# The mask of an attention block in two f32r parts, and three products moved ahead of a transpose

## The chip, the cores and the metric

The kernel runs on all eight cores of one Trainium2 chip. Each core computes the whole first layer for itself and then its own eighth of the pixels in the second layer. The cores do not talk to each other. The metric is device time in microseconds (us) of the slowest core; a median of several runs is given.

## The reference

The input x is 256 channels of 96 x 96 pixels. Layer 0 normalises it by groups, takes a frequency-filtered copy, and multiplies its own value projection by a mask:

```python
x = x + L0(_gn(x))        # mask and value projection
x = x + L1(_gn(x))        # deformable sampling: 4 heads, bilinear, softmax weights
...
# in L0:
FQ = freq_filter(fuse, 'high_pass')
fuse_Query = conv1x1(FQ, Wq, bq).reshape(B, C, H * W)
Fuse_Q_mask = max(fuse_Query.reshape(B * H, C * W), axis=0)
mask = (mask_KQ @ Fuse_Q_mask).reshape(B, C, H, W)    # mask_KQ comes out as ones
return fuse_Value + fuse_Value * mask
```

So per pixel the kernel needs the greatest query over groups of rows, that maximum spread back over the channels, and v * (1 + mask). After that comes x1 = x + v * (1 + mask), a second group normalisation over all of x1, and a gather of x1 at computed positions.

## The kernel before, in words

There are two blocks of code with a barrier between them. The first block (lines 338 to 710) loads x, takes statistics, projects v and analyses the low frequencies. The second block (lines 876 to 1455) has three parts.

**The loop of chunks.** The 9216 pixels are cut into 18 chunks of 512 columns. For chunk n, TensorE (PE) synthesises the low frequencies in `parts(n + 1)` (L1304: four f32r products of 512 columns), adds the mask to the psum of an older chunk in `spread(n - 4)` (L1344), computes queries in two halves (L1323: four plain f32 products of 256 columns in each half, which the trace shows as eight entries), and transposes x1 of a chunk five back in `turn(n - 5)` (L1358: eight f32 transposes). VectorE (DVE) takes the greatest queries (L979), multiplies v by 1 + mask (`product`, L1007) and takes statistics of x1 (L1014). ScalarE (ACT) squares, takes roots and copies what PE has transposed into a stage buffer (L1211), which the SP queue writes to a table in HBM (L893, L895). GpSimd (POOL) adds x and v to x1 (L932) and issues the loads of the synthesis basis (L233).

**The mask.** Three chunks make a round, and there are six rounds. At the end of a round DVE folds the maxima of its chunks (`fold`, L992 to L1001) and splits the result into parts whose sum has enough bits; `m_ready` tells PE. PE turns them with four transposes (`mask_turn`, L1332) into PSUM bank 5, ACT copies them out (`mask_out`, L1193), and `mask_ready` lets PE spread the round's three chunks with a constant matrix `pick`. In rounds 0 to 4 this stands inside the loop, where `mask_turn` comes between the two halves of the queries; in rounds 1 to 4 a `turn` of eight transposes stands between `mask_turn` and the next instruction that waits for `mask_ready` (L1290). In round 0 there is no such turn. Round 5 has its place behind the loop.

**Behind the loop.** PE turns x1 of chunk 13, then the mask of round 5, then half of x1 of chunk 14, then spreads chunks 15 to 17 into three banks, and turns the rest. DVE folds, takes statistics of chunk 13, then for chunks 15 to 17 multiplies (L1007) and, for 15 and 16, adds half of x1 itself (L1042); then the last statistics, the aggregate, a few tiny products with PE (L1394, L1398, L1407) and the index (L1086). POOL gathers (L947) once the index is there and all stores to the table have landed. The gather of 36 pieces fills the DMA engines from there nearly to the end.

All order is written out by hand; no planner moves anything. `pick` and the mask live in one tile, `pick_mask`, over all 128 partitions; its rows without a part are kept at zero, and the first block also uses the zeroed part for products that only keep PE at work (L643).

Of the kernel before, what the change touches and what calls it, by code (L numbers as in the profile page):

```python
# [17 lines left out]
F32 = mybir.dt.float32  # L18
# [9 lines left out]
P = 128  # L28
# [23 lines left out]
ROWS = 32  # L52
STACK = SPLITS * ROWS
BLOCKS = 8
CORES = 8
OWN = HW // CORES
OT = OWN // P
# [27 lines left out]
def shape_constants():  # L85

    freqs = range(-CUT, CUT)
    alone = [(a, b) for a in freqs for b in freqs if -CUT in (a, b)]
    pairs = [(a, b) for a in range(CUT) for b in range(-CUT + 1, CUT) if a > 0 or b > 0]
    yy, xx = np.divmod(np.arange(HW), W)  # L90
    n_a, n_p = len(alone), len(pairs)

    def phase(ab):
        return 2 * np.pi * ((ab[0] * yy + ab[1] * xx) % W) / W

    fns = [np.cos(phase(f)) for f in alone] + [np.sin(phase(f)) for f in alone]
    fns += [np.cos(phase(f)) for f in pairs] + [np.sin(phase(f)) for f in pairs] + [np.ones(HW)]
    n = len(fns)
    assert n <= ROWS
    basis = np.zeros((ROWS, HW))  # L100
    basis[:n] = fns
    b1, b2, b3 = split3(basis)


    ana = np.zeros((P, NT * STACK + P - STACK), np.uint16)
    ana[:, :NT * STACK] = np.stack([b1, b2, b3], 0).reshape(STACK, NT, P).transpose(2, 1, 0).reshape(P, NT * STACK)


    high = high_bits(basis)
    syn = np.concatenate([high, (basis - high).astype(np.float32), high])  # L110

    sel = np.zeros((STACK, 2, STACK), np.float32)
    for s in range(SPLITS):
        for to in range(3):
            for j in range(n):
                sel[s * ROWS + j, 0, to * ROWS + j] = 2.0 if 2 * n_a <= j < 2 * n_a + 2 * n_p else 1.0
            for j in range(n_a):
                sel[s * ROWS + j, 1, to * ROWS + n_a + j] = 1.0
                sel[s * ROWS + n_a + j, 1, to * ROWS + j] = -1.0
    group = np.zeros((P, P), np.float32)  # L120
    for c in range(P):
        group[c, c // PER_GROUP * PER_GROUP:(c // PER_GROUP + 1) * PER_GROUP] = 1.0 / PER_GROUP


    pick = np.zeros((P, 3, P), np.float32)
    for s in range(SPLITS):
        for t in range(3):
            for c in range(P):
                pick[s * BLOCKS + 3 * (3 * c + t) % BLOCKS, t, c] = 1.0
    return {  # L130
        "ana": ana, "syn": syn, "sel": sel, "group": group,
        "pick": bf16_bits(pick),
        "ident": np.eye(P, dtype=np.float32), "identb": bf16_bits(np.eye(P)), "identh": np.eye(P, dtype=np.float16),
    }

# [11 lines left out]
def build(nc, x, WqT, bq, WvT, bv, WpT, bp, own_grid, own_first, out):  # L147
# [8 lines left out]
    with ExitStack() as ctx:  # L156
# [47 lines left out]
        with ExitStack() as c0:  # L204
# [5 lines left out]
                pass  # L210
            v = sb0("v", [P, CB, HW])
            pick_mask = sb0("pick_mask", [P, CB * 2 * P])
            pick = pick_mask[:, 0:3 * P // 2].bitcast(BF16).rearrange("p (t c) -> p t c", t=3)
            mask = pick_mask[:, 3 * P // 2:(3 * P + CHUNK) // 2].bitcast(BF16)
            wq = sb0("wq", [P, CB, C])
            bqs = sb0("bqs", [P, C], BF16)
            ones = sb0("ones", [P, P], BF16)
# [17 lines left out]
            with ExitStack() as c1:  # L235
# [102 lines left out]
                with nc.Block(no_gpsimd_drain=True) as block:  # L338
                    @block.sync
                    def _(sp):  # L340
# [16 lines left out]
                        sp.dma_start(identb[:, :], k_["identb"].bitcast(BF16)).then_inc(late_landed, 16)  # L357
                        sp.dma_start(wq[:, :, :], WqT.rearrange("(t p) n -> p t n", p=P)).then_inc(late_landed, 16)
                        sp.dma_start(wp[:, :, :], WpT.rearrange("(t p) n -> p t n", p=P)).then_inc(late_landed, 16)
                        sp.dma_start(pick, k_["pick"].bitcast(BF16)).then_inc(late_landed, 16)  # L360
                        sp.dma_start(ident[:, :], k_["ident"]).then_inc(late_landed, 16)
                        sp.dma_start(own_at[:, :], own_first).then_inc(late_landed, 16)
                        sp.dma_start(sel, k_["sel"]).then_inc(sel_landed, 16)
                        sp.wait_ge(late_landed, 16 * 6)

                    @block.vector
                    def _(dve):
# [2 lines left out]
                        V.memset(column("eps"), EPS).then_inc(cst_ready, 1)  # L370
                        V.memset(ones[:, :], 1.0).then_inc(cst_ready, 1)
                        V.memset(bqs[:, :], 0.0).then_inc(cst_ready, 1)
                        V.memset(mask, 0.0).then_inc(cst_ready, 1)

                        def chunk_stats(t):

# [113 lines left out]
                    def _(pool):  # L490
# [39 lines left out]
                        for c in range(NCH):  # L530
# [7 lines left out]
                                            ALU.subtract).then_inc(ring_ready, 1)  # L538
                            if HIGHS <= c + AHEAD < NCH:
                                load_high(c + AHEAD)  # L540
                        pool.wait_ge(late_landed, 16 * 6)
                        for t in range(CB):
                            chain(G.tensor_scalar(wp[:, t, C:C + 2 * HEADS], wp[:, t, C:C + 2 * HEADS], W / (W - 1.0), 0.0, ALU.mult, ALU.add))
                        for n in range(2):
# [62 lines left out]
                    def _(pe):  # L607
# [32 lines left out]
                        def idle_turns(n):  # L640

                            for _ in range(n):
                                T.matmul(ps[:, 6, :], mask[:, 0:P], mask, start=True, stop=True)  # L643

                        pe.wait_ge(cst_ready, 5)
                        pe.wait_ge(stats_done, NCH - 4)
# [58 lines left out]
            with ExitStack() as c3:  # L705
# [17 lines left out]
                with ExitStack() as c2:  # L723
# [7 lines left out]
                    row_max = [sb2(f"row_max{i}", [P, 3, TPC, BLOCKS]) for i in range(2)]  # L731
                    bias_q = sb2("bias_q", [P, 2 * C])
                    m_f = sb2("m_f", [P, TPC, BLOCKS])
                    m_r = sb2("m_r", [P, TPC, BLOCKS])
                    m_p = sb2("m_p", [P, TPC, SPLITS, BLOCKS], BF16)

                coef_ready = sem("coef_ready")
                summed = sem("summed")
                stack_ready = sem("stack_ready")
# [136 lines left out]
                with nc.Block(no_gpsimd_drain=True) as block:  # L876
# [30 lines left out]
                    @block.gpsimd  # L907
                    def _(pool):
                        nc.gpsimd.memset(zeros, 0.0).then_inc(zeros_ready, 1)

                        def biased_grid():

# [39 lines left out]
                    def _(dve):  # L952
# [30 lines left out]
                        def fold(r):  # L983
# [11 lines left out]
                                                ALU.max).then_inc(m_folded, 1)  # L995
                                dve.wait_ge(m_folded, 4 * r + 2 * t)
                            link(dve, V.tensor_copy(m_p[:, :, 0, :], m_f[:, :, :]))
                            link(dve, V.tensor_tensor(m_r[:, :, :], m_f[:, :, :], m_p[:, :, 0, :], ALU.subtract))
                            link(dve, V.tensor_copy(m_p[:, :, 1, :], m_r[:, :, :]))
                            link(dve, V.tensor_tensor(m_f[:, :, :], m_r[:, :, :], m_p[:, :, 1, :], ALU.subtract))  # L1000
                            V.tensor_copy(m_p[:, :, 2, :], m_f[:, :, :]).then_inc(m_ready, 1)  # L1001

                        def product(n):

# [167 lines left out]
                    def _(act):  # L1172
# [17 lines left out]
                        def mask_out(r):  # L1190

                            act.wait_ge(m_turned, r + 1)
                            S.copy(mask[0:SPLITS * BLOCKS, :], ps[0:SPLITS * BLOCKS, 5, 0:CHUNK // 2].bitcast(BF16)) \  # L1193
                                .then_inc(mask_ready, 1)

                        def fill(n):
# [89 lines left out]
                    def _(pe):  # L1286
# [40 lines left out]
                        def mask_turn(r):  # L1327

                            pe.wait_ge(m_ready, r + 1)
                            o = ps[0:SPLITS * BLOCKS, 5, 0:CHUNK // 2].bitcast(BF16)  # L1330
                            for i in range(TPC):
                                m = T.transpose(o[:, i * P:(i + 1) * P], m_p[:, i, :, :].rearrange("p s b -> p (s b)"), identb[:, :])  # L1332
                            m.then_inc(m_turned, 1)

                        def spread(n):

                            pe.wait_ge(mask_ready, n // 3 + 1)
                            if n >= NCH - LAG:
                                pe.wait_ge(s2_ready, 2 * NCH)
                            elif n >= 2:  # L1340
                                pe.wait_ge(stage_ready, 2 * (n - 2) + 2)
                            elif n == 1:
                                pe.wait_ge(y_ready, 1)
                            T.matmul(ps[:, spread_bank(n), :], pick[:, n % 3, :], mask, start=True, stop=True).then_inc(mask_psum, 1)  # L1344

                        def turn(n, halves=(0, 1)):

# [35 lines left out]
                            queries(n, 1)  # L1383
                        turn(NCH - LAG - 1)
                        mask_turn(ROUNDS - 1)
                        turn(NCH - LAG, (0,))
                        for n in range(NCH - LAG + 1, NCH):
                            spread(n)
                        turn(NCH - LAG, (1,))
                        for n in range(NCH - LAG + 1, NCH):  # L1390
                            turn(n)

# [108 lines left out]
```

## Time and profile before

| | |
|---|---|
| three timed runs | 330.98, 333.86 and 342.32 us, median 333.86 |
| the profiled execution's own time | 331.17 us |
| its span on the slowest core (core 6) | 329.4 us (all cores: 325.2 to 329.4) |
| PE busy | 264.7 us, 80% |
| DVE busy | 256.3 us, 78% |
| ACT busy | 204.9 us, 62% |
| POOL busy | 148.3 us, 45% |

The span runs from the first to the last instruction of a core; about 1.8 us lie around it. A row of the chain of waits is a piece of the work that ended last: its start, its length and what it was. A row of the timeline is a run of like instructions of one engine; in brackets stands how long the engine sat idle before it, and what ended that. The granted clock is a share of TensorE's full 2.4 GHz, so 0.50 is 1.2 GHz. Starts of matmuls are measured, their ends are modelled.

### The profile page before, as it was taken

What the parts mean: (1) busy time and instruction counts of PE and PEld (TensorE: products, weight loads), DVE (VectorE), ACT (ScalarE), POOL (GpSimd) and SP (SyncE); (2) the same over time, 40 slices, a digit from 0 to 9 for tenths busy, and PEclk for the clock granted to TensorE, in tenths of its full rate; (3) what the DMA queues carried; (4) which work ended last, traced back from release to release, by engine and by line L of the source; (5) the groups of instructions that cost most, each with busy time, mean ns of one, the idle gap of its engine ahead of it and who ended that gap; (6) DMA issues with size and microseconds to landing.
All of it is one profiled execution on the core that took longest, in us unless ns stands there. A gap on an engine that the chain in (4) does not pass through costs nothing.

```text
span 329.4 us, 4458 instructions; the slowest of 8 cores (325.2 to 329.4 us)
## 1 busy us (share of the span) xinstructions
PE 264.7 (80%) x1413; PEld 204.2 (62%) x1413; DVE 256.3 (78%) x518; ACT 204.9 (62%) x366; POOL 148.3 (45%) x145
## 2 busy tenths in 40 slices
PE   0045988969997987999999999998555789778595
PEld 0012656847776654878888878887345569557384
DVE  2669999999997774476999989998885369765553
ACT  3543559799986837598898989985232283543400
POOL 6995335644432001113463736456433656656300
PEclk9997899999999995899999999999755559997969
DMA  6999394322210103110678787867894999999951
GB/s 162 301 339 330 115 279 109 96 65 67 64 34 9 42 0 91 30 48 0 173 208 206 218 215 213 229 212 241 267 308 123 280 315 318 328 313 330 288 193 34
DMA packets 35605, 59.21 MB, mean 180 GB/s; under 512 B 3355, under 2 KB 25662, under 8 KB 35454
## 3 DMA queue, kind: packets, MB, share of 16 engines
q1 hardware_dynamic: 26366, 32.84, 31.3%
q0 software_dynamic: 9216, 26.09, 29.3%
q8 instruction: 12, 0.20, 0.3%
q14 instruction: 11, 0.09, 0.1%
HBM read 38.66 MB, written 20.25 MB: 179 GB/s over the span
## 4 chain that ended last, share of the span: by engine, by line
PE 36%; DMA 16%; DVE 6%; issue 2%; POOL 2%; ACT 1%; DVEq 0%; POOLq 0%; ACTq 0%
PE ps L1323 19%; DMA v<-table,index 9%; DMA xs<-table,index 7%; PE ps L1304 6%; PE ps L1358 4%; PE ps L1429 2%; POOL v L947 2%; DVE stats L1014 1%; PE ps L1344 1%; DVE v L1007 1%; PE ps L1454 1%; PE ps L1290 1%; PE ps L1332 1%; PE ps L1455 0%; DVE xs L1042 0%
## 5 line engine op out<-in xcount | busy, mean ns | idle before, releaser
L1323 PE MATMUL ps<-wq,s_ring 128*128 128x256 f32 x288 | 69.8, 388 | 0.1
L932 POOL TENSOR_TENSOR xs<-xs,v 128x512 f32<-128x512 f32 x34 | 43.7, 1305 | 46.7 <-DVE v L1007 46.5
L1323 PEld LDWEIGHTS ps<-wq,s_ring 128*128 128x128 f32 x288 | 55.5, 196 | 8.2 <-issue 1.2
L574 ACT ACTIVATE a_ring<-xs,small 128x768 f32<-128x768 f32 x48 | 47.1, 1023 | 5.9 <-DVE mns L420 2.2
L1264 ACT ACTIVATE stage<-ident,weights 128x128 f32<-128x128 f32 x63 | 19.4, 387 | 22.1 <-PE ps L1455 20.4
L381 DVE BATCH_NORM_STATS2 stats<-xs 128x6 f32<-128x512 f32 x36 | 22.3, 680 | 11.2 <-DMA xs<-in_x_dram 11.2
L971 DVE TENSOR_TENSOR s_ring<-sq_ring,ps 128x512 f32<-128x512 f32 x36 | 24.1, 682 | 8.3 <-ACT ps L1182 7.3
L643 PE MATMUL ps<-pick_mask 128*128 128x512 bf16 x37 | 12.6, 494 | 20.8 <-DMA group<-const_group 20.8
L979 DVE TENSOR_REDUCE row_max<-ps 128x16 f32<-128x512 f32 x36 | 24.6, 684 | 5.9 <-PE ps L1323 5.9
L947 POOL DMA_INDIRECT v<-table,index x18 | 18.5, 1029 | 18.7 <-DVE index L1086 9.4
L581 ACT ACTIVATE v<-ps,small 128x512 f32<-128x512 f32 x36 | 22.7, 682 | 6.3 <-PE ps L636 6.2
L1304 PE MATMUL ps<-syn_ring,stack 96*128 96x512 f32 x72 | 24.7, 468 | 2.3 <-DVE s_ring L971 1.2
L1211 ACT COPY stage<-ps 128x512 f32<-128x512 f32 x36 | 20.4, 576 | 9.5 <-PE ps L1358 9.5
L1181 ACT ACTIVATE sq_ring<-ps 128x512 f32<-128x512 f32 x36 | 21.4, 595 | 7.8 <-PE ps L1304 7.7
L1007 DVE SCALAR_TENSOR_TENSOR v<-ps,v 128x1024 f32<-128x1024 f32 x18 | 22.0, 1221 | 4.6 <-PE ps L1344 4.6
L1429 PE MATMUL ps<-xs,stage 128*128 128x256 f32 x64 | 19.6, 447 | 7.1 <-DMA xs<-table,index 7.1
L947 POOL DMA_INDIRECT xs<-table,index x18 | 18.5, 1029 | 13.2 <-DMA xs<-table,index 9.2
L1358 PE MATMUL ps<-ident,xs 128*128 128x128 f32 x144 | 21.5, 296 | 3.3 <-POOL xs L932 3.3
L1188 ACT ACTIVATE s_ring<-s_ring 128x512 f32<-128x512 f32 x36 | 22.6, 629 | 2.4 <-DVE s_ring L971 2.4
L415 DVE TENSOR_REDUCE mxs<-a_ring 128x1 f32<-128x768 f32 x24 | 22.5, 939 | 0.2
L420 DVE TENSOR_REDUCE mns<-a_ring 128x1 f32<-128x768 f32 x24 | 22.5, 937 | 0.0
L233 POOL DMA_DIRECT2D syn_ring<-const_syn x18 | 9.5, 527 | 28.6 <-PE ps L1304 21.3
(173 smaller groups left out, 601.9 us busy)
## 6 DMA issues: line engine op xcount, KB each, us to landing
table<-stage SPq DMA_DIRECT2D x72, 256.0 KB, 3.7
xs<-in_x_dram SPq DMA_DIRECT2D x11, 768.0 KB, 15.6
syn_ring<-const_syn POOLq DMA_DIRECT2D x18, 192.0 KB, 4.6
syn_ring<-in_x_dram POOLq DMA_DIRECT2D x8, 256.0 KB, 3.0
ana<-const_ana SPq DMA_DIRECT2D x1, 1736.0 KB, 8.4
high_ring<-in_x_dram POOLq DMA_DIRECT2D x6, 256.0 KB, 3.0
out_dram<-own SPq DMA_DIRECT2D x9, 128.0 KB, 9.2
xs<-in_x_dram SPq DMA_DIRECT2D x1, 512.0 KB, 17.3
```

The costliest lines, as they stand in the source:

```text
L574: S.activation(a_ring[i % RING][:, :], xs[:, t, j * QCH:(j + 1) * QCH], ACT.Abs, scale=column(scale)[:, t:t + 1], bias=column(bias)[:, t:t ...
L581: S.activation(v[:, ob, c * CHUNK:(c + 1) * CHUNK], ps[:, v_bank(CB * c + ob), :], ACT.Identity, bias=column("bvp")[:, ob:ob + 1]).then_in ...
L932: nc.gpsimd.tensor_tensor(xs[:, cb, here], xs[:, cb, here], v[:, cb, here], ALU.add) \
L947: nc.gpsimd.indirect_dma_start(places[a], None, table, bass.IndirectOffsetOnAxis(ap=index[:, t, k:k + 1], axis=0)) \
L971: V.tensor_tensor(s2_ring[n % 2][cb][:, :], sq_ring[cb][:, :], ps[:, 2 * cb + 1, :], ALU.add).then_inc(s2_ready, 1)
L979: V.tensor_reduce(row_max[n // 3 % 2][:, n % 3, 2 * h:2 * h + 2, :], ps[:, 4 + h, :].rearrange("p (t g r) -> p t r g", t=2, r=BLOCKS), AX_ ...
L1007: V.scalar_tensor_tensor(v[:, :, columns(n)], both, 1.0, v[:, :, columns(n)], ALU.add, ALU.mult).then_inc(y_ready, 1)
L1188: S.activation(s2_ring[n % 2][cb][:, :], s2_ring[n % 2][cb][:, :], ACT.Sqrt).then_inc(root_ready, 1)
L1304: m = T.matmul(ps[:, 2 * cb + i, :], stack[:, i, cb * P:(cb + 1) * P], syn_ring[n % 2][0:STACK, :], start=True, stop=True)
L1323: m = T.matmul(o, s2_ring[n % 2][kb][:, i * P:(i + 1) * P], wq[:, kb, :], start=False, stop=kb == CB - 1, skip_group_check=True)
L1358: m = T.transpose(ps[:, 6 + h, a * C + cb * P:a * C + (cb + 1) * P], xs[:, cb, at:at + P], ident[:, :])
L1429: m = T.matmul(ps[:, PE_SUM[t % 2], 0:C], diag[t % DIAGS][n], places[place_of(t, k)][:, q * C:(q + 1) * C], start=n == 0, stop=n == NP - 1)
```

## The change

DVE writes two f32r parts (m_p 0 is m_f rounded to f32r, m_p 1 what is left) where it wrote three bf16 parts. The four transposes of a round are f32 with the f32 identity; the copy to SBUF takes 16 rows of 512 f32 words in place of 24 rows of 512 bf16. The product that spreads has 16 rows of f32r in both operands in place of 128 rows of bf16. `pick` becomes f32r, has a tile of its own, and is loaded on the POOL queue at the head of the second block, in place of the SP queue in the first. Behind the loop, the spreads of chunks 15 to 17 stand ahead of the whole turn of chunk 14.

```diff
+MASK_SPLITS = 2
...
-    pick = np.zeros((P, 3, P), np.float32)
-    for s in range(SPLITS):
+    pick = np.zeros((MASK_SPLITS * BLOCKS, 3, P), np.float32)
+    for s in range(MASK_SPLITS):
...
-        "pick": bf16_bits(pick),
+        "pick": pick,
...
-                        sp.dma_start(pick, k_["pick"].bitcast(BF16)).then_inc(late_landed, 16)
...
-                    m_r = sb2("m_r", [P, TPC, BLOCKS])
-                    m_p = sb2("m_p", [P, TPC, SPLITS, BLOCKS], BF16)
+                    m_p = sb2("m_p", [P, TPC, MASK_SPLITS, BLOCKS], F32R)
+                    mask = sb2("mask", [MASK_SPLITS * BLOCKS, CHUNK], F32R)
+                    pick = sb2("pick", [MASK_SPLITS * BLOCKS, 3, P], F32R)
...
                         nc.gpsimd.memset(zeros, 0.0).then_inc(zeros_ready, 1)
+                        nc.gpsimd.dma_start(pick[:, :, :], k_["pick"]).then_inc(pick_landed, 16)
...
                             link(dve, V.tensor_copy(m_p[:, :, 0, :], m_f[:, :, :]))
-                            link(dve, V.tensor_tensor(m_r[:, :, :], m_f[:, :, :], m_p[:, :, 0, :], ALU.subtract))
-                            link(dve, V.tensor_copy(m_p[:, :, 1, :], m_r[:, :, :]))
-                            link(dve, V.tensor_tensor(m_f[:, :, :], m_r[:, :, :], m_p[:, :, 1, :], ALU.subtract))
-                            V.tensor_copy(m_p[:, :, 2, :], m_f[:, :, :]).then_inc(m_ready, 1)
+                            V.tensor_tensor(m_p[:, :, 1, :], m_f[:, :, :], m_p[:, :, 0, :].bitcast(F32), ALU.subtract) \
+                                .then_inc(m_ready, 1)
...
-                            S.copy(mask[0:SPLITS * BLOCKS, :], ps[0:SPLITS * BLOCKS, 5, 0:CHUNK // 2].bitcast(BF16)) \
+                            S.copy(mask[:, :], ps[0:MASK_SPLITS * BLOCKS, 5, :]) \
                                 .then_inc(mask_ready, 1)
...
-                            o = ps[0:SPLITS * BLOCKS, 5, 0:CHUNK // 2].bitcast(BF16)
+                            o = ps[0:MASK_SPLITS * BLOCKS, 5, :]
                             for i in range(TPC):
-                                m = T.transpose(o[:, i * P:(i + 1) * P], m_p[:, i, :, :].rearrange("p s b -> p (s b)"), identb[:, :])
+                                m = T.transpose(o[:, i * P:(i + 1) * P], m_p[:, i, :, :].rearrange("p s b -> p (s b)").bitcast(F32), ident[:, :])
...
-                            T.matmul(ps[:, spread_bank(n), :], pick[:, n % 3, :], mask, start=True, stop=True).then_inc(mask_psum, 1)
+                            T.matmul(ps[:, spread_bank(n), :], pick[:, n % 3, :], mask[:, :], start=True, stop=True).then_inc(mask_psum, 1)
...
                         mask_turn(ROUNDS - 1)
-                        turn(NCH - LAG, (0,))
                         for n in range(NCH - LAG + 1, NCH):
                             spread(n)
-                        turn(NCH - LAG, (1,))
+                        turn(NCH - LAG)
                         for n in range(NCH - LAG + 1, NCH):
                             turn(n)
```

On TensorE behind the loop, the order before was this (L1358 is `turn`, L1332 `mask_turn`, L1344 `spread`):

```order
L1358 MATMUL ps<-ident,xs 128x128 x8
L1332 MATMUL ps<-identb,m_p 24x128 x4
L1358 MATMUL ps<-ident,xs 128x128 x4
L1344 MATMUL ps<-pick_mask 128x512 x3
L1358 MATMUL ps<-ident,xs 128x128 x28
L1394 MATMUL ps<-small,group 128x2
```

In the changed kernel the same place reads as follows (`turn` is now L1360, `spread` L1346):

```order
L1360 MATMUL ps<-ident,xs 128x128 x8
L1332 MATMUL ps<-ident,m_p 16x128 x4
L1346 MATMUL ps<-mask,pick 128x512 x3
L1360 MATMUL ps<-ident,xs 128x128 x32
L1395 MATMUL ps<-small,group 128x2
```

The four transposes of half a chunk have gone from ahead of the three spreads to behind them.

On VectorE the last fold before (L992, L994 fold; L997 to L1001 split; L1014 is the statistics that follow):

```order
L994 TENSOR_TENSOR m_f<-m_f,row_max 128x4x6
L997 CAST m_p<-m_f 128x4x8
L998 TENSOR_TENSOR m_r<-m_f,m_p 128x32
L999 CAST m_p<-m_r 128x4x8
L1000 TENSOR_TENSOR m_f<-m_r,m_p 128x32
L1001 CAST m_p<-m_f 128x4x8
L1014 BN_STATS stats<-xs 128x6 x2
L1007 SCALAR_TENSOR_TENSOR v<-ps,v 128x2x512
```

And now:

```order
L996 TENSOR_TENSOR m_f<-m_f,row_max 128x4x6
L999 CAST m_p<-m_f 128x4x8
L1000 TENSOR_TENSOR m_p<-m_f,m_p 128x4x8
L1014 BN_STATS stats<-xs 128x6 x2
L1007 SCALAR_TENSOR_TENSOR v<-ps,v 128x2x512
```

Three small instructions are gone from between the fold and the signal to TensorE, in this round as in the other five.

## Rows read from the trace of the kernel before

**Rows 1.** Stretches, core 6: length; busy PE, PEld, DVE, ACT, POOL; clock, DMA, GB/s.
```profile
148.00:222.00 74.00, 73.80 (x391) 61.10 (x392) 66.60 (x125) 66.17 (x129) 36.64 (x37) 1.00 0.69 186
...
233.00:235.00 2.00, 2.00 (x8) 1.15 (x8) 1.31 (x3) 1.06 (x2) 0.00 (x0) 0.50 0.54 182
```

**Rows 2.** Chain of waits in the loop (start, length, what), round 1.
```profile
161.36 0.23 PE ps L1344
161.59 1.73 PE ps L1323 x8
163.32 0.32 PE ps L1332 x4
163.64 1.04 PE ps L1358 x8
...
166.63 0.93 PE ps L1304 x4
...
169.52 0.87 PE ps L1358 x8
```

**Rows 3.** The same chain at round 0, without a turn.
```profile
147.21 0.34 PE ps L1332 x4
...
148.20 0.39 PE ps L1290
```

**Rows 4.** Weight loads by line and shape, 148.6 to 222: busy, mean ns, idle before.
```profile
L1304 PEld LDWEIGHTS ps<-syn_ring,stack 96*128 96x128 f32 x52 | 9.9, 189 | 1.8
L1344 PEld LDWEIGHTS ps<-pick_mask 128*128 128x128 bf16 x13 | 1.3, 97 | 3.6 <-issue 3.6
```

**Rows 5.** Timeline of PE, narrow windows: the first transposes behind a mask turn.
```profile
163.57 0.33 PE L1358 MATMUL ps<-ident,xs 128*128 128x128 f32 x1
...
163.74 0.38 PE L1358 MATMUL ps<-ident,xs 128*128 128x128 f32 x2
```

**Rows 6.** Chain of waits behind the loop.
```profile
231.57 0.20 DVE m_r L998
...
232.24 0.19 DVE m_p L1001
...
232.47 0.39 PE ps L1332 x4
...
234.29 1.23 DVE v L1007
```

**Rows 7.** Timeline behind the loop: ACT, weight loads, PE.
```profile
232.90 0.57 ACT L1193 COPY pick_mask<-ps 24x512 bf16<-24x512 bf16 x1 [2.57 <-PE ps L1332]
...
233.53 0.25 PEld L1344 LDWEIGHTS ps<-pick_mask 128*128 128x128 bf16 x2
233.62 1.49 PE L1344 MATMUL ps<-pick_mask 128*128 128x512 bf16 x3
```

**Rows 8.** Timeline of PE at the head of the block, at half clock.
```profile
123.99 1.19 PE L1304 MATMUL ps<-syn_ring,stack 96*128 96x512 f32 x2 [1.06 <-DVE stack L962]
...
124.55 1.05 PE L1304 MATMUL ps<-syn_ring,stack 96*128 96x512 f32 x2
```

**Rows 9.** Timeline of PE on core 1: the last mask turn.
```profile
232.54 0.60 PE L1332 MATMUL ps<-identb,m_p 128*24 128x128 bf16 x4 [2.81 <-DVE m_p L1001]
```

**Rows 10.** Timeline of the SP queue: first store of chunk 14 and last store.
```profile
234.48 0.36 SPq L893 DMA_DIRECT2D table<-stage  x1
...
245.16 0.51 SPq L895 DMA_DIRECT2D table<-stage  x1
```

**Rows 11.** The table's instructions from 243 to 252: landing of its last stores.
```profile
DMA to landing us min/median/max: 4.1/4.5/5.4
```

**Rows 12.** Timeline of DVE and POOL: the first index and the first gather.
```profile
250.16 0.17 DVE L1086 TENSOR_SCALAR index<-row 128x4 uint32<-128x4 f32 x1
...
251.20 1.35 POOL L947 DMA_INDIRECT v<-table,index  x1 [9.39 <-DVE index L1086]
```

**Rows 13.** Timeline of POOL at the head of the block.
```profile
126.33 0.51 POOL L233 DMA_DIRECT2D syn_ring<-const_syn  x1 [4.78 <-PE ps L1304]
```

More of the change, by code:

```diff
@@ L212, in build @@
             pick_mask = sb0("pick_mask", [P, CB * 2 * P])
-            pick = pick_mask[:, 0:3 * P // 2].bitcast(BF16).rearrange("p (t c) -> p t c", t=3)
-            mask = pick_mask[:, 3 * P // 2:(3 * P + CHUNK) // 2].bitcast(BF16)
+            still = pick_mask[:, 3 * P // 2:(3 * P + CHUNK) // 2].bitcast(BF16)
             wq = sb0("wq", [P, CB, C])
@@ L363, in _ @@
                         sp.dma_start(sel, k_["sel"]).then_inc(sel_landed, 16)
-                        sp.wait_ge(late_landed, 16 * 6)
+                        sp.wait_ge(late_landed, 16 * 5)
                     @block.vector
@@ L372, in _ @@
                         V.memset(bqs[:, :], 0.0).then_inc(cst_ready, 1)
-                        V.memset(mask, 0.0).then_inc(cst_ready, 1)
+                        V.memset(still, 0.0).then_inc(cst_ready, 1)
                         def chunk_stats(t):
@@ L540, in _ @@
                                 load_high(c + AHEAD)
-                        pool.wait_ge(late_landed, 16 * 6)
+                        pool.wait_ge(late_landed, 16 * 5)
                         for t in range(CB):
@@ L642, in idle_turns @@
                             for _ in range(n):
-                                T.matmul(ps[:, 6, :], mask[:, 0:P], mask, start=True, stop=True)
+                                T.matmul(ps[:, 6, :], still[:, 0:P], still, start=True, stop=True)
                         pe.wait_ge(cst_ready, 5)
@@ L733, in build @@
                     m_f = sb2("m_f", [P, TPC, BLOCKS])
-                    m_r = sb2("m_r", [P, TPC, BLOCKS])
-                    m_p = sb2("m_p", [P, TPC, SPLITS, BLOCKS], BF16)
+                    m_p = sb2("m_p", [P, TPC, MASK_SPLITS, BLOCKS], F32R)
+                    mask = sb2("mask", [MASK_SPLITS * BLOCKS, CHUNK], F32R)
+                    pick = sb2("pick", [MASK_SPLITS * BLOCKS, 3, P], F32R)
+                pick_landed = sem("pick_landed")
                 coef_ready = sem("coef_ready")
@@ L1337, in spread @@
                             pe.wait_ge(mask_ready, n // 3 + 1)
+                            if n == 0:
+                                pe.wait_ge(pick_landed, 16)
                             if n >= NCH - LAG:
```

## The prediction

> **What bounds the kernel now.** I read the stretches first, then the chain of waits, then single places in the timeline.
>
> The stretches [rows 1] show the loop as TensorE's: from 148 to 222 us PE is busy for 73.80 of 74.00 us at full granted clock, while DVE is busy for 66.60. The chain of waits agrees: in round 1 it holds nothing but PE [rows 2], one spread of 0.23 us, eight query entries of 1.73, four mask transposes of 0.32, eight turns of x1 and four synthesis products of 0.93. So in the loop a nanosecond on PE counts in full, and a nanosecond saved on DVE counts nothing.
>
> Behind the loop it is the other way round. PE waits for DVE's last part of the mask (2.8 us idle [rows 9]), and the chain [rows 6] goes through the split on DVE, PE's mask turn from 232.47, ACT's copy, the spread, and from 234.29 a run of DVE work that has no gap up to the aggregate. The index ends at 250.33 and POOL starts the first gather 0.87 us later [rows 12]. The gather is limited by its transfers, so what is gained or lost before it moves the end by as much.
>
> I take everything against the profiled execution's own 331.17 us (span 329.4). The median of the three timed runs is 333.86, and another run of the same code took 330.98, so the profiled one is near the low end of what this kernel does.
>
> **The change, part by part.**
>
> *Spreads in the loop.* Fifteen spreads (chunks 0 to 14) stand in the loop. A bf16 spread costs 0.23 us, an f32r product of the same 512 columns 0.93 / 4 = 0.233 [rows 2]; the bare product costs nothing more. But the weights are now f32: loads of 128 f32r columns take 189 ns, of the bf16 pick 97 [rows 4], and of the 13 pick loads in that stretch PEld sat idle 3.6 us before them, so they are not loaded ahead. What an exposed f32 load costs shows behind the mask turn [rows 5]: the second transpose starts 0.17 us after the first, where they follow at 0.87 / 8 = 0.109 [rows 2], so 0.06 more. I take 0.06 for each of the 13 and nothing for the two behind other work: **+0.8 us**. Bounds: 0.1 (15 x 0.007, all hidden), and 2.5 (13 x 0.19, the whole load exposed).
>
> The Trainium skill (TensorE: Matmul & The Clock Gate, section Weight-path perf modes — Fast Weight Load (FWL) and DoubleRow) speaks against this part: fast weight load needs 128 weights and an input that is not FP32, so pick would lose it. The trace agrees so far as bf16 loads take half the time of f32 ones. By the same page's columns / 1.2, a load without it is an estimate of 107 ns, which over 13 spreads would make this term 1.4 us.
>
> *Mask turns in the loop, rounds 1 to 4.* Four bf16 transposes take 0.32 us up to the turn of x1, and the first step of that turn takes 0.17 [rows 2, 5]. In f32 each takes 0.109, so four take 0.44, and 0.11 to 0.17 follows: 0.55 to 0.66 in place of 0.49. I take +0.11, with 0.06 and 0.17 as the bounds. The mask is also 0.2 us later (0.60 in place of 0.39 for the four until the last one's end: three steps of 0.109 and one latency of 0.27), but ACT's copy of 0.57 still ends within the eight transposes that follow, as those are pushed back by 0.11 and take 1.04 [rows 2, 7]. Four rounds: **+0.45** (0.25 to 0.7).
>
> *Round 0.* No turn covers the copy there, and the chain runs mask turn, copy, L1290 [rows 3]. An earlier `m_ready` wins nothing, since PE's eight query entries are just ending. The 0.2 us counts: **+0.2** (0.1 to 0.3).
>
> *DVE in the loop.* Three links of 0.22 us are gone from each of five folds, 3.3 us. PE never waits for them there [rows 1, 2], so **0**; if PE's cover were gone they would be worth up to that.
>
> *Behind the loop.* Now `m_ready` comes at the end of what is L998 today, the second of five links: 231.57 + 0.19 = 231.76 in place of 232.42 [rows 6], 0.66 us earlier. PE starts at 231.81. At full clock the f32 turn needs 0.60, to 232.41 (0.39 before). The copy is the same 512 columns, 0.57, starting 0.04 later: mask ready at 233.03, against 233.48. Today the pick load starts 0.05 behind that and the spread at 233.62, held up by 0.09 through the half turn of chunk 14 [rows 7]; that wait goes, so the spread could start at 233.08. At half clock (0.50 granted, 1.2 GHz, after PE had been idle [rows 1]) an exposed f32r load costs the difference of the first step, 124.55 - 123.99 = 0.56, and a plain step, 512 / 1.2 = 0.43 [rows 8], 0.13. The spread's result then comes 0.54 - 0.13 = **0.41 us earlier**. From there DVE's run moves as a whole, and so does POOL, which adds x1 behind it.
>
> The bounds: 0.7 earlier, if PE idles so much shorter that the clock stays up (a spread is 0.43 - 0.23 = 0.20 shorter, its exposed load 0.07); 0.2 later, if PE is at half clock already in the mask turn, as on core 1, where four bf16 transposes took 0.60 in place of 0.39 [rows 6, 9] and f32 ones would take up to 2 x 0.60.
>
> *Stores of chunk 14.* The first half's turn moves behind three spreads of 0.43, so its stores are issued near 236.1 in place of 234.48 [rows 10] (233.08, three spreads, four transposes of 2 x 0.109 with a latency, a copy of 0.57). SP had a gap there; the second half comes within 0.3 us of where it was. Four issues fit before the next at about 238.3. The last is issued at 245.16 and landings take 4.1 to 5.4 us [rows 10, 11], so the table is complete just before the index at 250.33. That is thin; see the rivals.
>
> *`pick` on POOL.* One more issue of about 0.5 us, in a stretch of 4.78 us in which POOL waits for PE [rows 13]; the first spread is 25 us later. SP loses one issue in the first block that nobody waits for on its own. **0**.
>
> Sum: 0.8 + 0.45 + 0.2 - 0.41 = +1.0. That gives 331.17 + 1.0 = **332.2 us**. With all bounds: -0.2 to +3.7, so 330.9 to 334.9.
>
> **The rivals.**
>
> 1. *The loads hide and the clock holds.* The f32r pick load slips under the product before it and the shorter idle time keeps PE at full clock: 0.1 + 0.25 + 0.2 - 0.7 = -0.15, 331.0 us. For it: in the synthesis products the same load hides in every step but the first. Against it: the pick load waits for a semaphore, and the one today does not hide. Chance 0.22.
> 2. *The stores become what the gather waits for.* Chunk 14's late half pushes the queue; the table lands when it did, while the index is 0.41 earlier, and the tail's gain is lost: 332.6 us. It decides if the last landing is later than the index. Chance 0.10.
> 3. *DVE bounds the loop after all.* Then 6 x 0.66 = 4.0 us come off and PE's additions hide: 327.2 us. For it: DVE's 66.60 of 74. Against it: no DVE piece in the loop's chain. Chance 0.04.
> 4. *The other side: f32r of 16 rows runs like plain f32.* Plain f32 makes two entries of each product, 256 columns in 0.43 us (1.73 / 4 [rows 2]). A spread of 512 columns would cost 0.86, 0.64 more; 15 of them 9.6 us, five mask turns in two passes 2.2, and the tail 3 x 0.43 - 0.66 = 0.6: 343.6 us, slower by over 2%. The point that decides is whether L1346 shows one entry or two. Against it: the synthesis products are declared as the same type and show one entry of 0.233 each. Chance 0.04.
>
> **How the numbers follow.** My forecast has a chance of 0.60. The predicted time is its sum, 332.2 us. The range starts at 329.9, rival 1 less what runs of the same code differ downwards (a few tenths), with rival 3 left out; it ends at 335.2, my upper bound of 334.9 and a few tenths for the run, with rival 4 left out. About 2% of the time, 6.7 us, is what a measurement can tell from no change. Only rival 4 lies beyond it; with scatter of the kind between 330.98 and 333.86, slower gets 0.05. Nothing I can name gains over 2%: 0.03. The rest is 0.92.
>
> **What would show it.** In the changed profile L1346 should have 18 entries, and the step from it to L1323 in the loop should be near 0.29 us. L1332's four entries should step by 0.109. From the end of the last fold's split to DVE's product of chunk 15 it is 234.29 - 232.42 = 1.87 us today; that should be 1.87 + 0.66 - 0.41 = 2.12. The loop's fourteen steps should be longer by about 1.4 us in all. Wrong would be: a loop of the same length (then rival 1), a gather that starts over 0.9 us behind the index (rival 2), or PE waiting in the loop (rival 3).

## The result, and the profile after

| | before | after |
|---|---|---|
| runs side by side, median of four | 338.09 us | 342.98 us |
| ratio after / before, 95% interval | | 1.0146 [1.0076, 1.0215] |
| profiled execution | 331.17 us | 336.36 us |
| its span on the slowest core | 329.4 us (core 6) | 334.4 us (core 1) |
| mean span of the eight cores | 327.4 us | 332.0 us |

Runs in which a die had a lower clock than the other stay out of the ratio, here and below, and stretches are read from cores without it; the two runs of the changed kernel that are left took 336.36 and 336.70 us. So the change costs about 5 us, where I forecast 1.0 and a range up to 335.2. It is a loss that is certain, and whether it is one of over 2% is not settled.

The page after, its first lines (busy time, share of the span and entries of each engine):

```profile
span 334.4 us, 4440 instructions; the slowest of 8 cores (328.4 to 334.4 us)
...
PE 271.8 (81%) x1413; PEld 207.7 (62%) x1413; DVE 256.7 (77%) x500; ACT 205.1 (61%) x366; POOL 147.4 (44%) x146
```

PE is busy for 7.1 us more than before with less data to read. The chain of waits of the changed kernel in round 1 (start, length, what), to be held against [rows 2]:

```profile
162.65 0.93 PE ps L1304 x4
163.58 0.42 PE ps L1346
164.00 1.92 PE ps L1323 x8
165.93 0.44 PE ps L1332 x4
166.36 0.87 PE ps L1360 x8
```

It is the same chain, and nothing but PE. The mask turn grew by 0.12 us as it should (0.44 for 0.32), and the turn of x1 behind it lost 0.17 (0.87 for 1.04). What grew against all that I had worked out is the spread, 0.42 for 0.23, and also the eight query entries *behind* it, 1.92 for 1.73; the queries themselves were not touched.

The loop can be counted to the end. From the first synthesis entry of chunk 3 to the last query entry PE has the same 460 entries in the same order in both kernels; only the steps between their starts differ. All eight cores agree within 0.05 us:

| steps, core 1 | change in us |
|---|---|
| 15 steps into a spread | +1.34 |
| 15 steps from a spread to the next entry | +2.71 |
| 15 steps behind that one | +1.49 |
| five mask turns with the steps beside them | -0.12 |
| all others | -0.04 |
| the stretch, 88.76 to 94.14 | **+5.38** |

So each spread costs 0.37 us more, spread over three steps: 0.09 into it, 0.18 to 0.20 out of it, 0.10 after that. From the last query entry to the index the cores gained 0.99 us in the mean (22.08 to 21.09), the first gather then waits 0.19 longer in the mean, and 5.38 - 0.99 + 0.19 = 4.58 meets the 4.65 by which the mean span grew. The loss is in the spreads, and all of it.

The timeline of PE and of its weight loads around one spread of the changed kernel (start, length, engine, line; in brackets the idle time before it):

```profile
168.83 1.27 PE L1304 MATMUL ps<-syn_ring,stack 96*128 96x512 f32 x4
170.03 0.49 PE L1346 MATMUL ps<-mask,pick 16*128 16x512 f32 x1
170.45 0.70 PE L1323 MATMUL ps<-wq,s_ring 128*128 128x256 f32 x2
...
170.03 0.18 PEld L1346 LDWEIGHTS ps<-mask,pick 16*128 16x128 f32 x1 [0.36 <-issue]
170.45 0.51 PEld L1323 LDWEIGHTS ps<-wq,s_ring 128*128 128x128 f32 x3 [0.24 <-issue]
```

The load of pick starts at 170.03, together with its product, and the load of the next queries at 170.45, together with theirs. Neither slips under the product ahead of it. One place of the kernel before (core 6), for comparison:

```profile
161.20 0.39 PE L1344 MATMUL ps<-pick_mask 128*128 128x512 bf16 x1
161.43 0.81 PE L1323 MATMUL ps<-wq,s_ring 128*128 128x256 f32 x3
...
161.19 0.10 PEld L1344 LDWEIGHTS ps<-pick_mask 128*128 128x128 bf16 x1 [0.27 <-issue]
161.20 0.85 PEld L1323 LDWEIGHTS ps<-wq,s_ring 128*128 128x128 f32 x4
```

There the load of pick starts with its product too, and the next entry still follows after 0.23 us. The load of the queries starts 0.23 us ahead of its own product. So a late pick load is not new; what is new is that it costs something, and that the load behind it is late as well. Two things could do that, and the change made both at once: the weights are f32r in place of bf16, and the product has 16 rows in place of 128.

### The profile page after: what moved, and what is told of

Read it like the earlier page. It is cut to its first block, busy times and chain, and to the rows that moved or that the text cites. A ratio compares the mean times of both kernels' runs of the same rounds, so it can differ in the third digit from the quotient of the medians.

```text
span 334.4 us, 4440 instructions; the slowest of 8 cores (328.4 to 334.4 us)
## 1 busy us (share of the span) xinstructions
PE 271.8 (81%) x1413; PEld 207.7 (62%) x1413; DVE 256.7 (77%) x500; ACT 205.1 (61%) x366; POOL 147.4 (44%) x146
## 4 chain that ended last, share of the span: by engine, by line
PE 36%; DMA 16%; DVE 6%; issue 2%; POOL 2%; ACT 1%; DVEq 0%; POOLq 0%; ACTq 0%
PE ps L1323 19%; DMA xs<-table,index 10%; DMA v<-table,index 6%; PE ps L1304 5%; PE ps L1360 3%; PE ps L1346 2%; PE ps L1430 2%; POOL v L949 2%; DVE stats L1014 1%; DVE v L1007 1%; PE ps L1455 1%; PE ps L1332 1%; PE ps L1290 1%; DVE xs L1042 0%; PE ps L1456 0%
## 5 line engine op out<-in xcount | busy, mean ns | idle before, releaser
L1323 PE MATMUL ps<-wq,s_ring 128*128 128x256 f32 x288 | 71.0, 392 | 0.0
L1323 PEld LDWEIGHTS ps<-wq,s_ring 128*128 128x128 f32 x288 | 54.0, 194 | 10.9 <-issue 4.4
L1430 PE MATMUL ps<-xs,stage 128*128 128x256 f32 x64 | 18.7, 424 | 6.3 <-DMA xs<-table,index 4.9
L949 POOL DMA_INDIRECT xs<-table,index x18 | 17.8, 990 | 13.3 <-DMA xs<-table,index 10.1
L1360 PE MATMUL ps<-ident,xs 128*128 128x128 f32 x144 | 21.2, 297 | 1.7 <-POOL xs L934 1.0
L1430 PE MATMUL ps<-v,stage 128*128 128x256 f32 x62 | 18.0, 438 | 5.2 <-issue 3.3
```

The costliest lines, as they stand in the source:

```text
L949: nc.gpsimd.indirect_dma_start(places[a], None, table, bass.IndirectOffsetOnAxis(ap=index[:, t, k:k + 1], axis=0)) \
L1323: m = T.matmul(o, s2_ring[n % 2][kb][:, i * P:(i + 1) * P], wq[:, kb, :], start=False, stop=kb == CB - 1, skip_group_check=True)
L1360: m = T.transpose(ps[:, 6 + h, a * C + cb * P:a * C + (cb + 1) * P], xs[:, cb, at:at + P], ident[:, :])
L1430: m = T.matmul(ps[:, PE_SUM[t % 2], 0:C], diag[t % DIAGS][n], places[place_of(t, k)][:, q * C:(q + 1) * C], start=n == 0, stop=n == NP - 1)
```

## The experiments

**Theory after the result:** the count of contracted rows makes a spread dear. The 96-row synthesis products and the 128-row queries stand on both sides of it, and nothing of a 16-row product overlaps with them. **Rival A:** it is the f32r type of a lone product. **Rival B:** it is the new order behind the loop or the new place of pick.

On the chip of experiments 1 to 3, cores 0 to 3 took 1.1 to 1.3 us more for the loop than cores 4 to 7 in all four kernels alike. I did not follow that up and give the loop of cores 4 to 7 there.

**1. The two f32r parts, padded to 128 rows of zeros.** The data are the same, only the rows of mask and pick are more.

```diff
-    pick = np.zeros((MASK_SPLITS * BLOCKS, 3, P), np.float32)
+    pick = np.zeros((MASK_ROWS, 3, P), np.float32)
...
-                    mask = sb2("mask", [MASK_SPLITS * BLOCKS, CHUNK], F32R)
-                    pick = sb2("pick", [MASK_SPLITS * BLOCKS, 3, P], F32R)
+                    mask = sb2("mask", [MASK_ROWS, CHUNK], F32R)
+                    pick = sb2("pick", [MASK_ROWS, 3, P], F32R)
...
+                        nc.gpsimd.memset(mask[:, :].bitcast(F32), 0.0).then_inc(mask_cleared, 1)
```

MASK_ROWS is 128, and ACT waits for `mask_cleared` ahead of its first copy. What was expected:

> The changed kernel, but mask and pick as tiles of 128 f32r rows, the 112 rows without a part held at zero (one memset and a longer pick load on POOL at the head of the block). Theory 1, the number of rows: a product of 16 rows cannot overlap with neighbours of 96 and 128 rows, and that costs 0.39 us a spread; with 128 rows the step from the spread to the next query entry falls from 0.42 to about 0.25, the stretch from the synthesis of chunk 3 to the last query entry falls from 94.1 to 89.0 to 89.8 us (88.8 before the change), and the time to about 0.985 of the changed kernel, no slower than the kernel before. Theory 2, the type: the f32 weight load is what costs, whatever the rows; then the step stays at 0.42, the stretch at 94 and the time at 1.014 of before.

Measured: 331.25 us (median of 12), before 332.21 on that chip (median of 18, by the same rule as the ratio), ratio 0.9974 [0.9949, 0.9999]. The loop takes 88.65 us. The chain in round 1, and the groups of the spread by shape from 148.6 to 222 us (busy us, mean ns of one, idle before), first padded, then as changed:

```profile
164.10 0.23 PE ps L1351
164.33 1.73 PE ps L1328 x8
166.05 0.44 PE ps L1337 x4
...
L1351 PE MATMUL ps<-mask,pick 128*128 128x512 f32 x13 | 5.1, 394 | 0.0
L1351 PEld LDWEIGHTS ps<-mask,pick 128*128 128x128 f32 x13 | 2.5, 190 | 0.6
```

```profile
L1346 PE MATMUL ps<-mask,pick 16*128 16x512 f32 x12 | 5.9, 494 | 0.0
L1346 PEld LDWEIGHTS ps<-mask,pick 16*128 16x128 f32 x12 | 2.2, 181 | 4.4 <-issue 4.4
```

Lines shift in this kernel: L1351 is the spread, L1328 the queries, L1337 the mask turn. With eight times as many rows the spread is back at 0.23 and the queries at 1.73. The load of 190 ns is all there, but it starts ahead of its product, as one place of the padded kernel's timeline shows:

```profile
170.08 0.40 PE L1351 MATMUL ps<-mask,pick 128*128 128x512 f32 x1
170.32 0.59 PE L1328 MATMUL ps<-wq,s_ring 128*128 128x256 f32 x2
...
169.85 0.19 PEld L1351 LDWEIGHTS ps<-mask,pick 128*128 128x128 f32 x1
```

It starts 0.23 us earlier than the product. Rival A falls: the type costs nothing in the loop (231 and 231 ns into and out of a spread, 233 and 227 in bf16). The new place of pick falls with it, as this kernel loads pick on POOL too.

**2. The kernel before, with only the 24 rows that carry data.** The type stays bf16; nothing else moves.

```diff
-                            T.matmul(ps[:, spread_bank(n), :], pick[:, n % 3, :], mask, start=True, stop=True).then_inc(mask_psum, 1)
+                            T.matmul(ps[:, spread_bank(n), :], pick[0:SPLITS * BLOCKS, n % 3, :], mask[0:SPLITS * BLOCKS, :], start=True, stop=True).then_inc(mask_psum, 1)
```

> The kernel before, with one edit: the product that spreads reads only the 24 rows of mask and pick that hold parts, in place of all 128. Everything else is bf16 and in the old order. Theory 1, the number of rows: the stretch from the synthesis of chunk 3 to the last query entry goes from 88.8 to about 93.5 to 94.3 us and the time to about 1.013 of before. Theory 2, the type: no change, 88.8 us, ratio 1.000.

Measured: 335.14 us, ratio 1.0108 [1.0053, 1.0164]; the loop 92.57 us, 3.80 more than before. The chain and the groups:

```profile
163.24 0.32 PE ps L1344
163.56 1.92 PE ps L1323 x8
...
L1344 PE MATMUL ps<-pick_mask 24*128 24x512 bf16 x12 | 4.6, 385 | 0.0
L1344 PEld LDWEIGHTS ps<-pick_mask 24*128 24x128 bf16 x12 | 1.1, 91 | 4.4 <-issue 4.4
```

Fewer rows alone make the kernel slower, by 0.25 us for each of the 15 spreads; the queries behind it are at 1.92 here too. That leaves 0.11 of the f32r spread, which is near the 0.09 by which its load is longer (181 and 91 ns). Since the load starts with its product in the 16-row kernel, I take the 0.11 for the longer load; that is argued, not shown. In the loop the type counts only where the row count has already taken the cover away.

**3. The change in its parts.** First the two f32r parts with the old order behind the loop, then the kernel before with the new order.

```diff
                         mask_turn(ROUNDS - 1)
+                        turn(NCH - LAG, (0,))
                         for n in range(NCH - LAG + 1, NCH):
                             spread(n)
-                        turn(NCH - LAG)
+                        turn(NCH - LAG, (1,))
```

> The changed kernel with the old order behind the loop: half of chunk 14's turn ahead of the last three spreads. Both theories: the loop as in the changed kernel, 94.1 us from the synthesis of chunk 3 to the last query entry. If the new order is what shortens the tail, the way from the end of the last split to DVE's product of chunk 15 grows from 1.85 to about 2.0 to 2.4 us; if it is the split alone, it stays within 0.1. Time within 0.3% of the changed kernel.

Measured: 337.45 us, loop 94.15 us, steps of 321, 427 and 320 ns around a spread as in the changed kernel. The loss is in the parts. From split to product it takes 1.85 or 1.86 us on three cores, where six cores of the changed kernel took 1.85 to 1.87, and 2.05 to 2.44 on the other five, where the granted clock fell in the mask turn or the first spread. At full clock the order is worth nothing here; what it is worth where the clock falls, this run doesn't tell.

> The kernel before with the new order behind the loop and nothing else. The loop as before, 88.8 us. From the end of the last split to DVE's product of chunk 15 1.87 us before; without the half turn ahead 0.1 to 0.2 less, 1.7. Time the same as before within 0.3%.

The edit is the same one turned round, in the kernel before. Measured: 331.10 us, ratio 0.9979 [0.9950, 1.0008], loop 88.77 us. From the end of the split to DVE's product of chunk 15 it takes 1.54 us on the four cores that kept the full clock through mask turn and first spread, as core 0 did before, and 1.97 at half clock, where it was 2.11 to 2.17. Between them lie core 3 with 1.76 and core 6 of the kernel before with 1.88, whose mask turn had the full clock and whose first spread had half. So the order is worth 0.1 to 0.2 us where the spread runs at half clock and nothing at full clock. With an unchanged loop, the other half of rival B falls.

**4. Where the cost begins: 64 and 96 rows.** The edit is that of experiment 1 with MASK_ROWS at 64 and at 96.

> Mask and pick as tiles of 64 f32r rows, 48 of them zero; otherwise like the changed kernel. If what costs is that the array takes another shape for products of 64 rows or fewer, the three steps around a spread (into it, out of it, and the next) sum to about 1.07 us as with 16 rows and the stretch from chunk 3 to the last query entry is 94.1 us. If what costs is how few rows there are, it lies between 88.7 and 94.1.

> Mask and pick as tiles of 96 f32r rows, the row count of the synthesis products. If the shape of the array decides, 96 rows are as good as 128: steps that sum to 0.68 us and a stretch of 88.7 us. If every row below 128 costs, the sum is 0.75 or more and the stretch 89.7 or more.

Measured: 64 rows took 334.36 us (one run), loop 94.13 to 94.19 us. Of 96 rows there is no time to compare; the loop is 88.62 to 88.66 us on six cores. The chain and the groups, 64 rows and then 96 (core 0):

```profile
160.66 0.42 PE ps L1351
161.08 1.92 PE ps L1328 x8
...
L1351 PE MATMUL ps<-mask,pick 64*128 64x512 f32 x13 | 6.4, 495 | 0.0
L1351 PEld LDWEIGHTS ps<-mask,pick 64*128 64x128 f32 x13 | 2.4, 183 | 4.7 <-issue 4.7
```

```profile
161.93 0.23 PE ps L1351
162.16 1.73 PE ps L1328 x8
...
L1351 PE MATMUL ps<-mask,pick 96*128 96x512 f32 x13 | 5.1, 394 | 0.0
L1351 PEld LDWEIGHTS ps<-mask,pick 96*128 96x128 f32 x13 | 2.5, 189 | 0.6
```

The cost does not grow as the rows shrink: 64 rows pay what 16 pay, and 96 pay nothing, as 128. It is a step between two classes of products. The Trainium skill (TensorEngine Tiling (Array Packing), sections Available Configurations and Key Properties) lists row tilings of 128, 64 and 32 rows, and says that changing the tiling mode "drains the TensorE". The trace agrees: 64, 24 and 16 rows among products of 96 and 128 cost 0.25 to 0.37 us each, 96 rows 0.00. That a plain product of few rows counts as another tiling mode, and that PE truly empties there, is my inference from the Trainium skill's page; the runs show only that the load of a product on the other side of the step does not start under the product ahead, and that the steps are longer.

Where two 16-row spreads follow each other behind the loop, the starts on core 1 of the changed kernel are 239.576, 239.911 and 240.140. The second step, 0.229, is as short as between 128-row ones (0.231 in the padded kernel): what costs is the change of row class and not the product. The first, 0.335, is no matter of rows: in the padded kernel it is 0.338 at full clock, and in bf16, on core 0 of the kernel before, 0.226. Behind the wait for the mask the pick load has no product ahead of it, and there the f32r type does cost, 0.11 us at full clock, and 0.17 at half (0.594 in the padded kernel, 0.427 before).

**5. The best of it, and the last mask turn.** The padded kernel keeps two things to test behind the loop: the order, and the clock. With the old order:

> The 128-row version with the old order behind the loop. The loop as in it, 88.7 us. From the split to DVE's product 1.86 to 2.1 us where PE is at full clock, 2.8 to 3.0 where it is at half, so 0 to 0.4 later than with the new order; the first stores of chunk 14 are earlier by over 1 us, so on no core does the last store land after the index. Time the same within 0.2%.

Measured: the lowest of its runs 328.90 us, beside 330.14 before on that chip, without an interval. Loop 88.65 us. From split to product it takes 1.86 us on core 6, 2.16 on core 4 and 2.48 to 2.58 on six cores. In the padded kernel with the new order it is 1.86 on four cores and 2.51 to 2.58 on four. So here the order is worth nothing at either level, where up to 0.4 was expected. What decides is the clock in the mask turn and the first spread (on core 4 it fell between the two), seen in the timeline of PE and in the stretches (length; busy PE, PEld, DVE, ACT, POOL; clock, DMA, GB/s) of core 6 in that kernel:

```profile
230.36 1.02 PE L1337 MATMUL ps<-ident,m_p 128*16 128x128 f32 x4 [2.15 <-DVE m_p L1003]
...
230.30:231.00 0.70, 0.64 (x4) 0.37 (x4) 0.70 (x3) 0.00 (x0) 0.00 (x0) 0.58 1.02 358
231.00:233.00 2.00, 1.34 (x4) 0.83 (x3) 0.62 (x2) 0.58 (x1) 0.00 (x0) 0.50 0.79 265
```

PE had stood idle for 2.15 us, the granted clock fell to 0.50 of 2.4 GHz, and four transposes took 1.02 us. On cores 0 to 3 of the same run, after the same 2.15 us, it stayed at 1.00 and they took 0.60, so the length of this gap alone does not decide it. I gave PE eight bf16 products of zeros to do in that gap:

```diff
                         turn(NCH - LAG - 1)
+                        pe.wait_ge(s2_ready, 2 * NCH)
+                        for _ in range(8):
+                            T.matmul(ps[:, 1, :], still[:, 0:P], still, start=True, stop=True)
                         mask_turn(ROUNDS - 1)
```

> The 128-row version with eight bf16 products of zeros on PE (bank 1, overwritten by the spread) while it waits for the last split behind the loop. If the half clock there costs what the rows of the 128-row version say (2.57 us from the split to DVE's product where the mask turn ran at 1.2 GHz, 1.86 where it ran at 2.4), all cores come to 1.75 to 1.9 us and the time is 0.3 to 0.7 us less than the 128-row version, about 0.995 of before. If the products delay the mask turn instead, the way grows to 2 us or more on every core.

Measured: lowest 328.67 us on the same chip, split to product 1.86 us on all eight cores. It was timed once more, on another chip:

> The mask in two f32r parts over 128 rows, the new order of the last spreads, and eight zero products in front of the last turn of the mask. The theory (rows of the product, not the type, cost the loop; the clock in the last mask turn costs the tail): loop of 88.7 us from the first synthesis product of chunk 3 to the last query entry on every core, split to DVE's product 1.86 us on every core, and a ratio of 0.993 to the kernel before (0.1 us less in the loop, 22.0 - 21.3 = 0.7 to 0.9 us less from the last query entry to the index, and the gather as before 0.87 us behind the index, of 331 us, and up to 1 us more where the last mask turn ran at half clock). Rival: the stores of chunk 14 become what the first gather waits for, then the gather stands over 0.9 us behind the index and the ratio is between 0.997 and 1.

Measured: 330.05 us, ratio 0.9969 [0.9943, 0.9995], where 0.993 was expected. Core 6 of this run, timeline and stretch:

```profile
229.47 1.67 PE L1394 MATMUL ps<-pick_mask 128*128 128x512 bf16 x7
231.56 0.60 PE L1337 MATMUL ps<-ident,m_p 128*16 128x128 f32 x4 [0.42 <-DVE m_p L1003]
...
231.50:232.20 0.70, 0.60 (x4) 0.28 (x4) 0.70 (x3) 0.00 (x0) 0.00 (x0) 1.00 1.01 348
```

The four transposes take 0.60 us at a clock of 1.00, on every core, and the path from the last query entry to the index is 21.25 to 21.27 us on every core, where it was 21.9 to 21.97 on the four slow ones. In the time of the whole kernel that is not to be seen: 0.9969 and 0.9974 lie in each other's intervals. Both intervals end just below 1, so the padded versions are about 0.3% ahead of the kernel before. None was run beside the changed kernel; their loops are 5.5 us shorter than its loop.

| kernel | rows, type | loop, us | ns into / out of / behind a spread |
|---|---|---|---|
| before | 128 bf16 | 88.77 | 233 / 227 / 216 |
| bf16_24rows | 24 bf16 | 92.57 | 329 / 315 / 320 |
| after, parts_only | 16 f32r | 94.14, 94.15 | 321 / 427 / 320 |
| f32r_64rows | 64 f32r | 94.15 | 321 to 327 / 420 / 320 |
| f32r_96rows | 96 f32r | 88.64 | 231 / 232 / 218 |
| f32r_128rows | 128 f32r | 88.65 | 231 / 231 / 215 |

## Why the prediction was wrong

**The spreads: the step that failed.** I wrote +0.8 us with bounds of 0.1 and 2.5; it is 94.14 - 88.65 = 5.49 against the same kernel with padding, outside the bounds. I priced the operand's type and let the row count go by, though the diff shows it as plainly. Two readings led there. The first: I took the idle time of 3.6 us ahead of the bf16 pick loads [rows 4] as a sign that they were not loaded ahead, and so looked for the price in the length of a load. They were indeed not loaded ahead. But in that kernel the spread costs 0.23 [rows 2], the bare product: this idle time cost nothing. The second: the upper bound had one load exposed, at 0.19, for each of 13 spreads. In truth three steps grew, and two of them belong to the neighbours: the load of the *next* entry is exposed as well, and the step into the spread is longer. The loop of before has no product under 96 rows, so my bound was drawn from rows that were near in another respect, the type. But the trace of before holds one place of this kind that I didn't look at, behind the loop and at half clock (core 6):

```profile
259.54 1.06 PE L1416 MATMUL ps<-wps,mg_wide 128*128 128x256 f32 x2
260.54 0.79 PE L1417 MATMUL ps<-bias_row,ones_row 1*128 1x256 f32 x1
...
259.55 0.34 PEld L1416 LDWEIGHTS ps<-wps,mg_wide 128*128 128x128 f32 x1
260.53 0.50 PEld L1417 LDWEIGHTS ps<-bias_row,ones_row 1*128 1x128 f32 x2 [0.65 <-issue]
```

The entries of 128 rows follow each other at 0.427 us; the step into the first one of 1 row is 0.564 and the step out of it 0.588, on all eight cores alike. Its load starts with it, where that of the last 128-row entry starts at 259.55, 0.42 us ahead. That few rows cost steps on both sides stood there; its size in the loop did not.

The estimate of 1.4 us that I had worked out by the Trainium skill (TensorE: Matmul & The Clock Gate, section Weight-path perf modes — Fast Weight Load (FWL) and DoubleRow) misses too: the f32 load is longer, as the page has it, 190 ns for 97, but at 128 rows nobody pays for it, and at 16 rows the price is 5.5.

**Mask turns, rounds 1 to 4.** Predicted +0.45 (0.25 to 0.7), measured -0.06 for each, -0.23 in all. The four transposes grew as worked out. What I had wrong is the sides: the step from the last query entry to the first transpose fell from 0.309 to 0.216, and the 0.17 at the head of the x1 turn [rows 5], which I let stand, fell to 0.109, as did the one ahead of it, from 0.150. These steps stand beside bf16 transposes only. So part of what I priced as an exposed f32 load was the price of going from f32 transposes to bf16 ones and back.

**Round 0.** Predicted +0.2 (0.1 to 0.3). Up to L1290 it is 1.06 to 1.27, +0.21, less the 0.09 by which the step into the turn is shorter, so +0.11. Within the bounds.

**DVE in the loop.** Predicted 0, and so it is: the chain holds no DVE in the loop of the changed kernel.

**Behind the loop.** Predicted -0.41 (-0.7 to +0.2), measured -0.85 on core 6 and -0.99 in the mean, beyond the bound. The chain of the changed kernel on core 1, and the stretch of its mask turn:

```profile
238.06 0.20 DVE m_p L1000
238.31 0.62 PE ps L1332 x4
238.95 0.58 ACT mask L1193
239.58 0.51 PE ps L1346
240.10 1.24 DVE v L1007
...
238.20:238.80 0.60, 0.49 (x4) 0.28 (x4) 0.60 (x3) 0.00 (x0) 0.00 (x0) 1.00 1.09 386
```

Three links less bring the end of the split forward by 0.66 us, as worked out; the padded kernel shows 4.00 to 3.35 from the last query entry. The changed kernel has 3.15, and bf16_24rows 3.81 with the old five links: 0.2 us more goes where PE is slowed down in the loop, presumably as DVE then has less left over. That is argued. And the clock held: after 1.96 us of idle time it was granted in full in the mask turn, on all eight cores, where before it was half or near it on six. From split to product it takes 1.87 us on core 6, in place of the 2.12 that I gave for the case of half clock. This is the half of rival 1 about the clock, to which I had given too small a chance. That the shorter gap is what did it is not shown: in parts_only, after 1.95 or 1.96 us on every core, one core's mask turn had 0.70, and in bf16_24rows six cores had the full clock after 2.61. The exposed f32r load, which I had put at 0.13 at half clock and 0.07 at full, measured 0.17 and 0.11 (experiment 4).

**The stores.** Rival 2 (the stores become what the gather waits for) came true on three cores of eight. On core 6 the timeline has the last store, the index and the first gather:

```profile
249.99 0.61 SPq L896 DMA_DIRECT2D table<-stage  x1
...
254.49 0.17 DVE L1086 TENSOR_SCALAR index<-row 128x4 uint32<-128x4 f32 x1
...
256.20 1.07 POOL L949 DMA_INDIRECT v<-table,index  x1 [10.06 <-DMA table<-stage]
```

The last store lands 0.63 us behind the index, and the gather starts 1.55 behind it in place of the 0.87 of [rows 12]; 1.09 and 1.46 on cores 0 and 7. The other five start 0.88 or 0.89 behind it, the slowest core among them, so this costs the kernel nothing to be seen. I had called the margin thin; with order_only one core has 1.43. It is not the length of the tail alone: in the padded kernel with the zero products, whose tail is 0.8 us shorter than before, no core starts the gather more than 0.88 behind the index.

**Rivals 3 and 4, and pick.** DVE did not bound the loop. The spread is one entry each, 18 in all, so 16 rows of f32r do not run like plain f32. The load of pick takes POOL 0.49 us at 123.84 on core 1 and lands in 2.0; the first spread there starts at 152.63. That is 0, as predicted.

The chances put 0.92 on no change beyond 2%, and the ratio of 1.0146 lies there, but the range of 329.9 to 335.2 ends 1.2 us under the lowest run.

## What to carry to other kernels

A product that contracts few rows among products that contract many isn't cheaper: here 64 rows or fewer cost a loop that TensorE bounds 0.25 to 0.37 us each time, and zeros up to the neighbours' row count cost nothing. Before pricing an operand's type, lay every shape of the new instruction beside its neighbours in the trace, and look for that class in the whole trace, not only in the stretch at issue. Where the trace holds no instruction of it, say so and widen the range to several steps around it, the neighbours' loads included. Idle time ahead of a weight load is no price by itself: the steps between the starts of the products tell whether it costs anything.

## What the runs showed of the hardware that I had not expected

- An f32r load of 190 ns is wholly hidden behind f32r and f32 products of 96 or 128 rows: 231 ns from entry to entry. The bf16 load of 97 starts only with its own product (161.19 and 161.20) and costs nothing either (233 and 227). Behind a wait the f32r load costs 0.11 us more than the bf16 one at full clock.
- Between a row count of 64 and one of 96 lies a step of 0.37 us for each lone f32r product among products of 96 and 128, and between 16 and 64 there is none.
- Going from f32 entries to bf16 transposes and back costs too: 0.09 us on the way in (0.309 to 0.216 when they became f32) and 0.12 on the way out. The bf16 spread of 128 rows pays nothing of the kind, so it isn't the type alone. No run here took this apart.
- Idle times of PE of the same length can end at either level of the clock: after 2.15 us in the padded kernel the mask turn had 1.00 on four cores and 0.50 to 0.56 on the other four; after 2.8 in the kernel before, 1.00 on two and 0.50 to 0.59 on six. With zero products up to 0.42 to 0.44 us ahead of it, all sixteen cores of two runs had 1.00.
